# Three-layer field-interaction kernel: the 0/1 matrix travels with the fields, and TensorE runs more idle passes

### What does this kernel compute?

```python
# inputs: (512, 39, 16); each filter: (39*39 or 128*39, 128)
x0 = xk = inputs
outs = []
for W in filters:
    z = einsum('bfd,bgd->bfgd', x0, xk).reshape(b, f * g, d)
    cur = einsum('bpd,pm->bmd', z, W)
    outs.append(cur)
    xk = cur
return sum(concatenate(outs, axis=1), axis=-1)     # sum over d
```

### What does the change do?

The 0/1 matrix was its own input of 103 x 59 numbers with its rows for both halves of `xhl`. Now it has 39 rows and stands as the first 59 columns of the field array. The first transfer, on SyncE's queue, brings the matrix and the first 512 field columns; the second, on ScalarE's queue, brings the other 512. GpSimd alone builds `sel`, in eight casts (four parts, each once for rows 0 to 38 and once for rows 64 to 102), and VectorE clears the rows between. ScalarE copies the first `base` before it rounds the third quarter of the fields. TensorE runs 50 idle passes instead of 40 at the start, and 16 more between the five shift matmuls and layer 1.

```diff
-WARM, WARM_LAST, WARM_COLS = 40, 40, 128
+WARM, WARM_MID, WARM_LAST, WARM_COLS = 50, 16, 40, 128
-SEL_BY_DVE = [-1, 0]
-SEL_BY_POOL = [(1, 4), (4, PT)]
+SEL_PARTS = [(-1, 0), (0, 1), (1, 4), (4, PT)]
+X_PARTS = [(0, SEL + N // 2), (SEL + N // 2, SEL + N)]
...
         def _(sp):
-            sp.dma_start(xrow[:, :], xrows[:, :]).then_inc(x_loaded, 16)
+            c0, c1 = X_PARTS[0]
+            sp.dma_start(xrow[:, c0:c1], xrows[:, c0:c1]).then_inc(x_loaded[0], 16)
...
             keep_warm(vbank[0], WARM)
             for item in SHIFTED[:AHEAD]:
                 shift(*item)
+            keep_warm(Sbank, WARM_MID)
             todo = SHIFTED[AHEAD:]
...
-            act.dma_start(selraw[:, :], selects[:, :]).then_inc(sel_loaded, 16)
+            c0, c1 = X_PARTS[1]
+            act.dma_start(xrow[:, c0:c1], xrows[:, c0:c1]).then_inc(x_loaded[1], 16)
...
             act.wait_ge(gap_ready, 1)
-            act.wait_ge(x_loaded, 16)
+            act.wait_ge(x_loaded[0], 16)
             head_x(0)
             head_x(1)
+            copy_base(0)
+            act.wait_ge(x_loaded[1], 16)
             head_x(2)
-            copy_base(0)
             head_x(3)
             copy_base(1)
...
-            dve.wait_ge(sel_loaded, 16)
-            dve.tensor_copy(sel_out(-1, 0), sel_in(-1, 0)).then_inc(sel_dve_ready, 1)
-            dve.tensor_copy(sel_out(0, 1), sel_in(0, 1)).then_inc(sel_dve_ready, 1)
+            dve.memset(sel[F // 32 * 32:REST_ROW, :, :].bitcast(F32), 0.0).then_inc(gap_ready, 1)
             for part in range(HEADS):
-                dve.wait_ge(x_loaded, 16)
+                if part % 2 == 0:
+                    dve.wait_ge(x_loaded[part // 2], 16)
                 rest_x(part)
...
             pool.memset(zeros[:, :], 0.0).then_inc(zeros_ready, 1)
-            pool.wait_ge(sel_loaded, 16)
-            for t0, t1 in SEL_BY_POOL:
-                pool.tensor_copy(sel_out(t0, t1), sel_in(t0, t1)).then_inc(sel_pool_ready, 1)
+            pool.wait_ge(gap_ready, 2)
+            pool.wait_ge(x_loaded[0], 16)
+            pool.wait_ge(zeros_ready, 1)
+            for part, (t0, t1) in enumerate(SEL_PARTS):
+                if part:
+                    pool.wait_ge(sel_ready, 2 * part)
+                pool.tensor_copy(sel_out(0, t0, t1), sel_in(t0, t1)).then_inc(sel_ready, 1)
+                pool.wait_ge(sel_ready, 2 * part + 1)
+                pool.tensor_copy(sel_out(REST_ROW, t0, t1), sel_in(t0, t1)).then_inc(sel_ready, 1)
+            pool.wait_ge(sel_ready, 2 * len(SEL_PARTS))
             for part in range(len(W0_PARTS)):
                 symmetrise(part)
```

More of the change, by code:

```diff
@@ L94, in rows_of, with cin @@
     return F * min(SPT, SHIFTS - SPT * t)
-def cin(nc, xrows, selects, xcols, xdiag, w0, w1, w2, y12t, y3):
+def cin(nc, xrows, xcols, xdiag, w0, w1, w2, y12t, y3):
     with ExitStack() as ctx:
@@ L106, in sem @@
             return ctx.enter_context(nc.semaphore(name))
-        xrow = sb("xrow", [F, N])
+        xrow = sb("xrow", [F, SEL + N])
         xhl = sb("xhl", [ROWS_HL, N], F32R)
-        selraw = sb("selraw", [ROWS_HL, SEL])
         sel = sb("sel", [ROWS_HL, PT + 1, ROWS], F32R)
@@ L150, in cin @@
         table_ready = sem("table_ready")
-        x_loaded = sem("x_loaded")
-        sel_loaded = sem("sel_loaded")
+        x_loaded = [sem(f"x_loaded{i}") for i in range(len(X_PARTS))]
         gap_ready = sem("gap_ready")
@@ L155, in cin @@
         rest_ready = sem("rest_ready")
-        sel_dve_ready = sem("sel_dve_ready")
-        sel_pool_ready = sem("sel_pool_ready")
+        sel_ready = sem("sel_ready")
         shift_full = sem("shift_full")
@@ L206, in sel_in, with sel_out @@
         def sel_in(t0, t1):
-            pitch = [SEL, ROWS_HL]
+            pitch = [SEL + N, F]
             if t0 < 0:
-                return bass.AP(selraw, 0, [pitch, [0, SPT], [1, F]])
-            return bass.AP(selraw, SPT * t0, [pitch, [SPT, t1 - t0], [1, SPT], [1, F]])
-        def sel_out(t0, t1):
+                return bass.AP(xrow, 0, [pitch, [0, SPT], [1, F]])
+            return bass.AP(xrow, SPT * t0, [pitch, [SPT, t1 - t0], [1, SPT], [1, F]])
+        def sel_out(row, t0, t1):
             if t0 < 0:
-                return sel[:, 0, :].rearrange("p (s f) -> p s f", f=F)
-            return sel[:, t0 + 1:t1 + 1, :].rearrange("p t (s f) -> p t s f", f=F)
+                return sel[row:row + F, 0, :].rearrange("p (s f) -> p s f", f=F)
+            return sel[row:row + F, t0 + 1:t1 + 1, :].rearrange("p t (s f) -> p t s f", f=F)
         block = ctx.enter_context(nc.Block())
@@ L249, in shift @@
                     pe.wait_ge(rest_ready, (k + 1) * HEADS // NB)
[L250 to L253, removed]
+                if k == 0 and t in [a for a, _ in SEL_PARTS]:
+                    pe.wait_ge(sel_ready, 2 * ([a for a, _ in SEL_PARTS].index(t) + 1))
                 if u >= len(shift_banks):
@@ L370, in head_x @@
                 at = slice(part * HW, (part + 1) * HW)
-                act.activation(xhl[0:F, at], xrow[:, at], ACT.Copy).then_inc(head_ready, 1)
+                act.activation(xhl[0:F, at], xrow[:, SEL + part * HW:SEL + (part + 1) * HW], ACT.Copy).then_inc(head_ready, 1)
             def copy_base(k):
@@ L448, in rest_x @@
                 dve.wait_ge(head_ready, part + 1)
-                dve.tensor_tensor(xhl[REST_ROW:ROWS_HL, at], xrow[:, at], xhl[0:F, at].bitcast(F32),
+                dve.tensor_tensor(xhl[REST_ROW:ROWS_HL, at], xrow[:, SEL + part * HW:SEL + (part + 1) * HW], xhl[0:F, at].bitcast(F32),
                                   ALU.subtract).then_inc(rest_ready, 1)
@@ L599, in _ @@
                 fold(j)
-_INS = ["xrows", "selects", "xcols", "xdiag", "w0", "w1", "w2"]
+_INS = ["xrows", "xcols", "xdiag", "w0", "w1", "w2"]
 def kernel(r_inputs, L0_rec_f0, L0_rec_f1, L0_rec_f2):
@@ L621 @@
     w0 = np.concatenate([w0, np.zeros((P - ROWS, PT, 2, M), w0.dtype)])
-    selects = np.zeros((ROWS_HL, SEL), f0.dtype)
-    for c in range(SEL):
-        selects[[c % F, REST_ROW + c % F], c] = 1
+    selects = (fs[:, None] == np.arange(SEL) % F).astype(f0.dtype)
     w1, w2 = (np.asarray(w).reshape(F, M, M).transpose(1, 0, 2).reshape(M, F * M) for w in (L0_rec_f1, L0_rec_f2))
@@ L640 @@
             diag[b * D:(b + 1) * D, :, b, F] = 1
-        arrays = (rows, selects, xcols, diag.reshape(TILE, -1), w0, w1, w2)
+        arrays = (np.concatenate([selects, rows], axis=1), xcols, diag.reshape(TILE, -1), w0, w1, w2)
         in_maps.append({n: np.ascontiguousarray(a) for n, a in zip(_INS, arrays)})
```

### What does the profiler show before the change?

One profiled execution on the slowest core, in us unless ns is written; L12 is line 12 of the kernel. 1 busy time (PEld: TensorE's weight loads), 2 busy tenths in 40 slices (PEclk: granted clock), 3 DMA queues, 4 the chain that ended last, 5 costly groups with the idle time before them and its releaser, 6 DMA issues.

```text
span 103.0 us, 1728 instructions; the slowest of 8 cores (100.5 to 103.0 us)
## 1 busy us (share of the span) xinstructions
PE 90.8 (88%) x538; PEld 67.1 (65%) x538; DVE 73.3 (71%) x215; ACT 54.2 (53%) x175; POOL 62.1 (60%) x65
## 2 busy tenths in 40 slices
PE   6906899999999999799899899899899985998970
PEld 6902445445488888588588688688678854867760
DVE  3094925667448889999968998968990867699402
ACT  5403593050088888449849449849442693861210
POOL 1095099996006899819868927887934188486000
PEclk9996559999999999999999999999999999999999
DMA  2899999999500000000000000000000000000010
GB/s 62 214 250 285 303 318 338 322 329 358 206 1 6 3 3 0 0 0 13 0 0 0 6 0 0 3 0 3 0 0 6 0 0 10 0 0 0 0 19 6
DMA packets 3573, 7.89 MB, mean 77 GB/s; under 512 B 773, under 2 KB 1221, under 8 KB 3436
## 3 DMA queue, kind: packets, MB, share of 16 engines
q1 hardware_dynamic: 3460, 7.76, 24.4%
q10 hardware_dynamic: 104, 0.02, 0.1%
HBM read 7.68 MB, written 0.10 MB: 76 GB/s over the span
## 4 chain that ended last, share of the span: by engine, by line
PE 61%; DVE 25%; DMA 4%; issue 4%; ACT 4%; DVEq 0%; ACTq 0%
DVE acc L504 10%; PE l1bank L270 7%; DVE x L518 7%; PE Sbank L270 6%; PE vbank L300 6%; PE vbank L302 5%; PE vbank L301 5%; PE l1bank L335 5%; PE sbank L296 4%; PE sbank L298 4%; PE sbank L297 4%; DMA selraw<-selects 4%; PE Sbank L315 4%; DVE xhl L449 3%; PE sbank L261 2%
## 5 line engine op out<-in xcount | busy, mean ns | idle before, releaser
L411 ACT ACTIVATE prod<-sbank,xcol 128x128 f32<-128x128 f32 x144 | 41.2, 369 | 20.1 <-PE sbank L298 17.3
L574 POOL TENSOR_TENSOR prod<-prod,prod 128x512 f32<-128x512 f32 x28 | 36.1, 1290 | 22.3 <-ACT prod L411 19.6
L504 DVE SCALAR_TENSOR_TENSOR acc<-vbank,xcol,acc 128x128 f32<-128x128 f32 x152 | 42.4, 340 | 4.9 <-PE vbank L302 4.7
L300 PE MATMUL vbank<-w1h,x1l 128*128 128x512 f32 (+1 forms) x37 | 15.4, 417 | 0.5 <-DVE acc L504 0.5
L564 POOL TENSOR_TENSOR w1l<-w1raw,w1h 128x512 fp32r<-128x512 f32 (+1 forms) x10 | 12.2, 1278 | 3.4 <-ACT w1h L367 3.4
L302 PE MATMUL vbank<-w1l,x1h 128*128 128x512 f32 (+1 forms) x37 | 14.1, 380 | 0.0
L301 PE MATMUL vbank<-w1h,x1h 128*128 128x512 f32 (+1 forms) x37 | 14.0, 379 | 0.0
L296 PE MATMUL sbank<-w1h,x1h 128*128 128x512 f32 x33 | 13.4, 405 | 0.0
L298 PE MATMUL sbank<-w1h,x1l 128*128 128x512 f32 x33 | 12.9, 391 | 0.0
L297 PE MATMUL sbank<-w1l,x1h 128*128 128x512 f32 x33 | 12.8, 389 | 0.0
L497 DVE TENSOR_SCALAR acc<-vbank,xcol 128x128 f32<-128x128 f32 x16 | 4.8, 342 | 6.6 <-PE vbank L302 5.0
(11 more groups left out here) (61 smaller groups left out, 111.6 us busy)
## 6 DMA issues: line engine op xcount, KB each, us to landing
w1raw<-w SPq DMA_DIRECT2D x9, 256.0 KB, 7.8
w2raw<-w SPq DMA_DIRECT2D x4, 512.0 KB, 14.4
xd<-xdiag SPq DMA_DIRECT2D x1, 1280.0 KB, 11.8
w0pair<-w SPq DMA_DIRECT2D x3, 256.0 KB, 4.8
w2raw<-w SPq DMA_DIRECT2D x1, 448.0 KB, 16.0
w1raw<-w SPq DMA_DIRECT2D x1, 192.0 KB, 8.2
xrow<-xrows SPq DMA_DIRECT2D x1, 156.0 KB
xcol<-xcols SPq DMA_DIRECT2D x1, 156.0 KB, 8.4
```

Source lines behind the costliest of these rows:

```text
L300: pe.matmul(out, l, wh, start=True, stop=False)
L411: op = act.activation(out[:, e * M:(e + 1) * M], sbank[k % RING][:, e * M:(e + 1) * M], ACT.Copy, scale=xcol[:, j * F + f + e:j * F + f + ...
L504: op = dve.scalar_tensor_tensor(a, src, x, a, ALU.mult, ALU.add)
L574: pool.tensor_tensor(p[:, :], o[:, :], p[:, :], ALU.add).then_inc(adds_done[j], 1)
```

### How fast was the old version?

| | before |
|---|---|
| time, median of 2 runs | 105.85 us (105.27 to 106.42) |
| time of the profiled execution | 104.73 us |
| its span on the slowest core | 103.0 us |
| PE / DVE / ACT / POOL busy | 88% / 71% / 53% / 60% |
| fields `xrow` and matrix `selraw` issued, two queues | 0.74 us |
| first rounding of the fields starts | 3.98 us |
| first shift matmul starts | 8.49 us |
| first matmul of layer 2 starts | 27.73 us |

### What did the forecast say?

Layer 1 was taken to wait for the spreading matmuls' inputs, with the chain almost TensorE alone from there. Earlier inputs -0.5, first pairs -1.55, shifts -0.75, idle passes +1.75: -1.05 us, so 104.8 us, range 102.6 to 107.4.

### Faster or slower?

New time over old: 0.9894, so faster.

| | before | after |
|---|---|---|
| time, median | 105.38 us (19 runs) | 104.10 us (20 runs) |
| ratio to before, 95% interval | | 0.9894 (0.9868 to 0.9919) |
| time of the profiled execution | 104.73 us | 104.08 us |
| its span on the slowest core | 103.0 us | 102.3 us |
| PE / DVE / ACT / POOL busy | 88% / 71% / 53% / 60% | 90% / 71% / 54% / 63% |

The change made the kernel 1.1% faster. Executions in which a whole die ran at a lower clock are left out of every ratio here.

A forecast was written before the change was run, and what follows sets the result against it.

The forecast's parts named there:

- Rests and casts of the 0/1 matrix start near 4.0 us: Ahead of layer 1: rests of the rounded fields and casts start near 4.0 us instead of 5.2 to 5.6.
- The first rests stay stretched and end near the fiftieth pass, at 6.45 us: Before the shift matmuls: the 50 idle passes, 0.109 us each, end at 6.45, close to when the first rests are done.
- The last rest at 10.2 us instead of 10.7: Second half's rounding, behind the copy of the base: last two rests stretched again, early gain shrinks to 0.5 us.
- The 16 passes cost 1.75 us at full clock: Ahead of layer 1: 16 new idle passes on TensorE add 1.75 us to the chain.
- The clock holds over TensorE's idle stretch before the last rest: TensorE idle only about 2.6 us, between 7.6 and 10.2; the clock was expected to hold.
- the 2.3 us of the forecast: Gain from a held clock: 1.55 us on layer 1's first two pairs, 0.75 on the three shifts around them.
- The way to a slower kernel: Idle stretch lowers the clock, 16 passes take 3.5 us, layer 1's first pairs stay slow: about 108.0 us; slower by over 2%: 0.20.
- The lower end of the range: Before layer 1: rests not stretched, the last at 9.2 us, for 102.6 us.

### Why was the prediction right, and which of its steps were not?

The prediction said 104.8 us, 1.05 us less than before; measured were 104.1 us and a ratio of 0.9894 (0.9868 to 0.9919), so 1.1% less. The size came out right by luck: errors of opposite sign cancelled. The last rest came 0.54 us earlier than forecast, and what stands behind it up to layer 2 took 0.41 us more than before instead of 0.55 us less.

**Main cause of the outcome.** The gain is the earlier inputs', and the idle passes gave about half of it back. With the new transfers, casts and order of roundings alone, and the old idle passes, the kernel took 102.67 us, ratio 0.9769 (0.9717 to 0.9822) to the kernel before. With the new idle passes alone on the kernel before it took 105.95 us, ratio 1.0082 (1.0042 to 1.0121). The full change lies between them, at 0.9894.

**Rests and casts of the 0/1 matrix start near 4.0 us: right.** The first cast started at 3.66 us and the first rest at 4.16; the casts ended at 7.3 us, where 7.4 was forecast, and the additions at 10.3, as forecast.

**The first rests stay stretched and end near the fiftieth pass, at 6.45 us: the first step that failed.** They took 0.42 us each and were done at 5.0 us. The 50 passes lasted until 6.5 us on the slowest core, so it was they that the first shift matmul waited for; with 40 passes it started at 5.2 us. The prediction had the end of the passes right, and took it for free because it held the inputs to be as late. Behind that matmul stand the copy of the base, the third and fourth rounding and the last rest, so ten passes set back all of layer 1: with the new inputs and no passes behind the shift matmuls it started at 10.80 us on the slowest core with 50 passes, and at 9.05 with 40.

**The last rest at 10.2 us instead of 10.7: right in kind, too small.** It ended at 9.66 us on the slowest core, 1.04 us earlier than before where 0.5 was forecast. Beside GpSimd's additions the rests were again longer: the last two took 1.60 us, where the first two, with only casts beside them, took 0.84. No run moved the additions away, so that they are the cause is argued from the overlap. The Trainium skill (SBUF — State Buffer, section Who interferes with whom) says that a VectorE instruction with two SBUF inputs contends with a GpSimd instruction that reads SBUF, and that the one behind is blocked for as long as the other runs. The trace agrees in kind: one rest took 0.95 us beside the additions, and the third cast, started while a rest ran, took 0.38 us instead of 0.28. It doesn't show the cast blocked to the end of the rest: 0.23 us of the rest were left, and the cast took 0.10 us more.

**The 16 passes cost 1.75 us at full clock: wrong by its price.** The 0.109 us a pass was read from the 40 passes at the start, which ran at the half level. In the chain of a core where the clock held, the 16 passes took 0.91 us; on the slowest core, where it fell as they began, they took 1.73 us, which is why the number in the sum fitted. Core 0 of the changed kernel, in its chain:

```profile
9.01 0.91 PE Sbank L317 x16
```

**The clock holds over TensorE's idle stretch before the last rest: the main step that failed.** It held on three cores of eight in the profiled execution, and in none of 19 executions did it hold on all eight. No row of the kernel before had shown a clock that held over such a stretch. On the slowest core TensorE did nothing from 7.5 to 9.7 us, less than the 2.6 us of the forecast, and the granted clock was 0.58 and 0.57 from 10 to 14 us. What layer 1 gained there is 0.84 us (from its first matmul to layer 2's it took 15.13 us instead of 15.97), not the 2.3 us of the forecast, and the 16 passes did not bring the clock back for it: without them the slowest core's clock also fell between 10 and 11 us and came back between 13 and 14. Layer 1 was slow for less of its work because it started late. The sum on the slowest core reads: last rest -1.04, from there to layer 1 +1.25, layer 1 -0.84, together -0.63 us, as the first matmul of layer 2 moved from 27.73 to 27.10 us; the two profiled executions differ by 0.65 us (104.73 and 104.08), the medians by 1.28.

**The way to a slower kernel**, in which the idle stretch lowers the clock and the 16 passes and layer 1's first pairs run at half speed, is what happened on the slowest core, with the first pair slow and not the second. Its price was wrong: passes at half speed cost 1.73 us and not 3.5, so even with the clock low the kernel was not slower. Its sum was off as well: -0.5 and +3.5 us make 108.9 us and not 108.0, and either lies above the stated range, which ended at 107.4. The lower end of the range, 102.6 us, was put down to a last rest at 9.2 us, which by the same sum gives 103.8.

That the idle stretch was what lowered the clock was shown by putting the same 16 passes of the full change into it, ahead of the fourth shift matmul instead of behind the fifth: the mean clock was 0.995 or more on every core in four executions, layer 1 started at 9.82 us on the slowest core instead of 11.97, and the kernel took 101.1 to 101.9 us, ratio 0.9674 (0.9623 to 0.9725). Not settled is how the loss divides between the 10 passes at the start and the 16 later: without the 16 the ratio was 0.9874 (0.9808 to 0.9941), without the 10 it was 0.9829 (0.9746 to 0.9913).

### What carries over to other kernels?

Idle passes belong where TensorE would wait anyway, ahead of the matmul with the late input; behind it they stand in the chain at full price, and on the slowest core here the clock fell all the same. A lead of idle passes is free only until the first input is there, so when the inputs come earlier the lead has to shrink and not to grow. And a gain that depends on the clock counts only when it holds on every core, since the time is the slowest one's.

### What did the runs show of the hardware?

Fifty identical passes on eight cores of one execution lasted from 4.25 to 5.52 us. Where they were short, the rate doubled on the way. Weight loads of core 1 of the changed kernel in stretches of 1 us (busy time with count, granted clock, DMA share, GB/s):

```profile
2.00:3.00 1.00, 1.00 (x11) 1.00 0.87 241
...
4.00:5.00 1.00, 1.00 (x20) 1.00 0.86 227
```

The row's granted clock reads 1.00 throughout, both in a microsecond that touches 11 passes and in one that touches 20. So at the start of a program the pace of the passes has to be read, not the clock row. With the idle passes alone added to the kernel before, 16 passes at a granted clock of 0.50 took 1.73 us, 0.108 each, which is the 1.2 GHz level; 16 passes in 0.90 us of weight loads later on core 1, at a granted clock of 1.00, are 0.056 each, the 2.4 GHz level. The Trainium skill (TensorE: Matmul & The Clock Gate, section What's actually happening) says that the number of slow matmuls at the start varies from run to run of one kernel. The trace agrees as far as it goes: within one execution the same 50 passes differ from core to core.

How long TensorE had idled did not by itself tell whether the clock fell. In one execution of the kernel with 40 passes at the start and 16 behind the shifts, TensorE waited 0.95 us for the last rest on two cores: from 8 to 10 us the granted clock was 0.50 on the one and 1.00 on the other. On three more cores of it the wait was 1.46 us, and the mean clock was 0.983 on two of them and 0.996 on the third.

A mean clock near 1 does not by itself mark a fast core, as it counts the start as 1.00. In one execution of the kernel before, the slowest core took 103.9 us at a mean of 1.000 and another took 102.8 us at 0.967; why that core was slow is not shown.
